# An image transformer on one core: the general PSUM banks, the lags between events and the place of the perceptron

## The chip, the cores and the metric

The program runs on one core of one Trainium2 chip. The metric is the device time of one execution in microseconds; the kernel before takes 5527.72 us, the median of three runs (5526.61 to 5533.45). The engines are named as in the profile: PE (TensorE, with PEld for its weight loads), DVE (VectorE), ACT (ScalarE), POOL (GpSimd), SP (SyncE, which issues DMAs).

## What is computed

A chain of blocks over 32 images and texts: patch embedding and four transformer layers over the 197 tokens of each image, an embedding of 77 text tokens, then over the 274 tokens together an attention, a mixture of experts, a dilated attention and a second mixture. The change touches the function that computes the transformer layers and, with other arguments, the attention over 274 tokens. A transformer layer is:

```python
for i in range(DEPTH):                                  # 4 layers, 8 heads of 16, width 128
    y = layernorm(h, ln1_w[i], ln1_b[i])
    q, k, v = heads(y @ qkv_w[i] + qkv_b[i])
    attn = softmax(q @ k.T * scale); o = attn @ v
    h = h + (o @ proj_w[i] + proj_b[i])
    y = layernorm(h, ln2_w[i], ln2_b[i])
    y = gelu(y @ fc1_w[i] + fc1_b[i])                   # 128 -> 256
    h = h + (y @ fc2_w[i] + fc2_b[i])                   # 256 -> 128
```

## The kernel before

`attention_phase` is called twice: as "vit" for the image transformer (197 tokens, groups of G = 4 images, 4 layers, with the perceptron) and as "att" for the attention over 274 tokens (groups of 2, one layer, no perceptron). In "vit" the two 128-token tiles of a head fit one PSUM bank side by side (2 x 197 of 512 columns), which the code calls `wide`; in "att" they don't.

A round is one group of images in one layer, so "vit" has 32 rounds. The residual stays in SBUF (H). All engines walk through one list of events, `order`, made by `order_of`: each event is put at a tick, the list is sorted by ticks, and each engine does its part of each event strictly in this order. Ticks have no length in time. Every image has Jb = 8 jobs (heads) of two events each: "s" (scores, L350, whose row maxima DVE takes at L594) and, later, "st" (transposed scores, L363, which ACT turns into exponentials at L480). A round begins PER = 36 ticks behind the one before: J = 32 jobs and FC_GAP = 4 ticks without st. Rounds overlap, so that near each tick stand an s of one round and an st of an earlier one.

Around the jobs each image has: "z" (first layer norm applied, ACT L445), "yT" (turned by PE L327, copied by ACT L438), "qk" (PE L333, ACT L468, then POOL cuts the result into three bf16 parts, L518 to L527), "v" (PE L338, DVE L584), "split" and "stack" (SP writes the parts to DRAM, L294, and gathers them in 12 DMAs, L304), "m" (row maxima turned by PE L372, copied by DVE L612, brought in by three DMAs, L310), two "pv" (products with the values, PE L388), "os" (accumulators copied by ACT L488), "o" (turned back by PE L397, normalised by DVE L621 and L622), "oT" (PE L407, ACT L492), "proj" (PE L413, DVE L632), and for the perceptron "z2", "y2T", "fc1" (PE L420, Gelu on ACT L499) and "fc2" (PE L427, DVE L640). Statistics and a reciprocal square root for all images of a round are on DVE ("statsA", "statsC", "rsqrt"; the last product is L576).

PSUM has eight banks. Four (SB) form a ring for s and st: the event four places later in the ring needs the bank that DVE or ACT has emptied, so PE can be two ticks ahead of them. Two (OB) hold the accumulators of pv. Two (GB) serve everything else in turn, in the order of the list: `needs` says how many an event takes (two for qk, o and fc1), and `bank_of` waits until the user before the last has been read.

The perceptron of the four images of a round is put together: fc1 of images 0 to 3 at four successive ticks, those of the FC_GAP. Gelu and exponential lie in different tables of ACT; a table is loaded ahead of the first Gelu, and a dummy exponential behind the last image's Gelu (L505) brings the other table back, so that a round has two loads.

Of the kernel before, what the change touches and what calls it, by code (L numbers as in the profile page):

```python
# [13 lines left out]
P = 128  # L14
BATCH = 32
HEADS, HD = 8, 16
SLOT = 32
# [53 lines left out]
def attention_phase(nc, tag, H, tokens, group, layers, w, ident, identb, mask_in):  # L71
# [21 lines left out]
    assert not mlp or 2 * PER + 12 > LAST_STATS  # L93
# [55 lines left out]
    with ExitStack() as ctx:  # L149
# [37 lines left out]
        OS = sb("OS", [P, 2, T])  # L187
        RD = sb("RD", [P, 2, nt, 4])
        ON = sb("ON", [P, G, nt, P])
# [18 lines left out]
        gready = [signal(f"gready{i}") for i in range(2)]  # L208
        gfree = [signal(f"gfree{i}") for i in range(2)]
        z_ready = signal("z_ready")  # L210
# [63 lines left out]
        with nc.Block(no_gpsimd_drain=True) as block:  # L274
# [39 lines left out]
            def _(e):  # L314
                for ev, k, g, j in order:
# [13 lines left out]
                    if ev == "qk":  # L329
                        e.wait_ge(yT_ready, u + 1)  # L330
                        for x in range(2):
                            bank, done = bank_of(e, (ev, k, g, x))
                            e.matmul(bank[:, 0:T], Wqk[:, lw, x * P:(x + 1) * P], yT[:, g, :],  # L333
                                     start=True, stop=True).then_inc(done, 1)
                    if ev == "v":
# [39 lines left out]
                    if ev == "pv":  # L375
                        first = j - QUAD + 1
                        if first % Jb == 0 and u > 0:

                            e.wait_ge(os_ready, u)

                        for i in range(first, j + 1):
                            b, n = suse["st", k, i]
                            e.wait_ge(sfree[b], n + 1)
                        for t in range(nt):
                            for h in range(first % Jb * HEADS // Jb, first % Jb * HEADS // Jb + 4):
                                i = first - first % Jb + (h if wide else h * nt + t)
                                at = t * T if wide else 0
                                mm = e.matmul(OB[h // 4][SLOT * (h % 4):SLOT * (h % 4 + 1), 0:T],  # L388
                                              VA[:, q, g, t, h, :], PR[:, (k * J + i) % SLOTS, at:at + T],
                                              start=(t == 0), stop=(t == nt - 1))  # L390
                        mm.then_inc(pv_done, 1)
                    if ev == "o":
                        e.wait_ge(os_ready, u + 1)
                        for x in range(2):
                            bank, done = bank_of(e, (ev, k, g, x))
                            for t in range(nt):
                                mm = e.transpose(bank[:, t * P:(t + 1) * P],  # L397
                                                 OS[:, x, geo.start[t]:geo.start[t] + P], ident[:, :])
                            mm.then_inc(done, 1)

                        e.wait_ge(done, use[ev, k, g, 1][1] + 1)
                        e.sem_inc(o_turned, 1)
# [13 lines left out]
                    if ev == "fc1":  # L416
                        e.wait_ge(y2T_ready, u + 1)
                        for x in range(2):
                            bank, done = bank_of(e, (ev, k, g, x))
                            e.matmul(bank[:, 0:T], W1[:, lw, x * P:(x + 1) * P], y2T[:, g, :],  # L420
                                     start=True, stop=True).then_inc(done, 1)
                    if ev == "fc2":
# [10 lines left out]
            def _(e):  # L433
# [16 lines left out]
                for ev, k, g, j in order:  # L450
# [12 lines left out]
                    if ev == "qk":  # L463
                        if k > 0:
                            e.wait_ge(split2, 2 * (u - G + 1))
                        for x in range(2):
                            bank, free = filled(e, (ev, k, g, x))
                            e.activation(qk32[:, g, x, :], bank[:, 0:T], ACT.Identity,  # L468
                                         bias=colsA[:, lw, x:x + 1]).then_inc(free, 1)
                        b, n = use[ev, k, g, 1]  # L470
                        e.wait_ge(gfree[b], n + 1)
# [10 lines left out]
                    if ev == "os":  # L482
                        e.wait_ge(pv_done, 2 * (u + 1))

                        if u > 0:
                            e.wait_ge(o_turned, u)
                        for x in range(2):
                            a = e.activation(OS[:, x, :], OB[x][:, 0:T], ACT.Identity)  # L488
                        a.then_inc(os_ready, 1)
                    if ev == "oT":  # L490
# [4 lines left out]
                        e.sem_inc(free, 1)  # L495
                    if ev == "fc1":
                        for x in range(2):
                            bank, free = filled(e, (ev, k, g, x))
                            e.activation(hid[:, g, x, :], bank[:, 0:T], ACT.Gelu,  # L499
                                         bias=colsA[:, lw, 6 + x:7 + x]).then_inc(free, 1)  # L500
                        b, n = use[ev, k, g, 1]
# [36 lines left out]
            def _(e):  # L538
# [21 lines left out]
                for ev, k, g, j in order:  # L560
# [56 lines left out]
                    if ev == "o":  # L617
                        for x in range(2):
                            bank, free = filled(e, (ev, k, g, x))
                            o4 = bank[:, 0:nt * P].rearrange("p (t h s) -> p t h s", t=nt, s=SLOT)  # L620
                            linked(e.reciprocal(RD[:, x, :, :], o4[:, :, :, HD]))  # L621
                            e.tensor_tensor(  # L622
                                ON[:, g, :, x * 64:(x + 1) * 64].rearrange("p t (h d) -> p t h d", d=HD),
                                o4[:, :, :, 0:HD], RD[:, x, :, :].unsqueeze(3).to_broadcast([P, nt, 4, HD]),
                                ALU.mult).then_inc(free, 1)
                        b, n = use[ev, k, g, 1]
                        e.wait_ge(gfree[b], n + 1)
                        e.sem_inc(on_ready, 1)
# [1685 lines left out]
```

## Time and profile before

| | |
|---|---|
| median of three runs | 5527.72 us |
| the profiled execution: its time, its span | 5537.36 us, 5535.2 us |
| busy over the span: PE, PEld, DVE, ACT, POOL | 76%, 54%, 64%, 40%, 43% |
| mean granted clock of TensorE over the span | 0.86 |
| stretches read: "vit" in full course, "att" in full course | 195 to 2065 us, 2450 to 2950 us |

Views of the profile used here: the busy time of each engine in a stretch (with PEclk, the granted clock as a share of 2.4 GHz, and the share of DMA); groups of instructions by line (busy time, mean ns of one, idle time of the engine just before them and what ended it); who waited for whom; one line's instructions with the starts of the first and the last; and the timeline, where instructions of one kind that follow each other are merged. Of PE, weight loads (PEld) and products (PE) are told apart; fp32 products come as several instructions.

### The profile page before, as it was taken

To read this page: it belongs to the slowest core of one execution; us is meant where nothing else is said; L and a number is where in the kernel's file an instruction comes from. 1 tells how busy PE (TensorE), PEld (TensorE's weight loads), DVE (VectorE), ACT (ScalarE), POOL (GpSimd) and SP (SyncE) were. 2 spreads that over 40 slices of the span, in tenths; PEclk is the share of its full clock that TensorE was granted. 3 is DMA by queue.
4 is the path that set the end of the run, shared out by engine and by line. 5 is a ranking of instruction groups with operands and counts; after the bars stand their busy time and mean duration, and the time that the engine had idled before them with its cause. 6 is when DMAs were issued, how large, how long until landed. Compare 5 with 4: busy or idle time off the path is not lost. (4 is left out here: it accounts for less than half of the span.)

```text
span 5535.2 us, 99650 instructions
## 1 busy us (share of the span) xinstructions
PE 4201.7 (76%) x31045; PEld 2976.9 (54%) x31045; DVE 3540.1 (64%) x11340; ACT 2192.7 (40%) x5283; POOL 2356.6 (43%) x2960
## 2 busy tenths in 40 slices
PE   9588788788887881388885779777999999993460
PEld 8355555555555551244443469654666666662460
DVE  3666666666666665577774743477888888885332
ACT  1366666666666661255553546431111111110120
POOL 2232332333333221122220766664666666675547
PEclk9788988988889895588887889898999999995685
DMA  6322222222222220322224222222000000003332
GB/s 194 75 65 63 61 65 67 62 64 69 60 65 63 59 52 21 90 66 57 63 59 130 88 67 71 64 76 53 5 5 4 5 5 4 5 5 97 92 111 77
DMA packets 506465, 333.07 MB, mean 60 GB/s; under 512 B 263041, under 2 KB 465233, under 8 KB 503393
## 3 DMA queue, kind: packets, MB, share of 16 engines
q1 hardware_dynamic: 483489, 284.71, 20.0%
q0 software_dynamic: 20224, 41.00, 2.6%
q8 instruction: 258, 4.23, 0.3%
q14 instruction: 254, 2.08, 0.1%
q10 hardware_dynamic: 2240, 1.05, 0.1%
HBM read 208.37 MB, written 116.52 MB: 59 GB/s over the span
## 5 line engine op out<-in xcount | busy, mean ns | idle before, releaser
L594 DVE TENSOR_REDUCE vit_Mx<-vit_ps 128x2 f32<-128x394 f32 x1024 | 568.4, 567 | 456.5 <-PE vit_ps L350 420.1
L1713 PE MATMUL dil_ps<-dil_AT,dil_spread 128*128 128x274 f32 (+9 forms) x2496 | 704.7, 394 | 46.1 <-DVE dil_AV L1876 42.9
L518 POOL CAST vit_parts<-vit_qk 128x197 bf16<-128x197 f32 x256 | 82.1, 351 | 1264.3 <-ACTq L472 1224.3
L1775 POOL TENSOR_TENSOR dil_AV<-dil_AV 128x548 f32<-128x548 f32 (+8 forms) x288 | 402.2, 1397 | 459.3 <-DVE dil_AV L1876 454.8
L480 ACT ACTIVATE vit_PR<-vit_ps 128x394 f32<-128x394 f32 x1024 | 485.2, 498 | 269.6 <-PE vit_ps L363 231.6
L1713 PEld LDWEIGHTS dil_ps<-dil_AT,dil_spread 128*128 128x128 f32 x2496 | 425.6, 191 | 251.0 <-issue 133.1
L1876 DVE TENSOR_TENSOR dil_AV<-dil_ps,dil_vpad 128x274 f32<-128x274 f32 (+9 forms) x1248 | 473.9, 410 | 118.0 <-PE dil_ps L1713 103.3
L1844 DVE TENSOR_TENSOR dil_PR<-dil_q,dil_kpad 128x1096 f32<-128x1096 f32 (+5 forms) x416 | 459.9, 1125 | 3.5 <-ACT dil_kpad L1742 3.1
L350 PE MATMUL vit_ps<-vit_KS,vit_QS 96*128 96x197 bf16 x2048 | 368.7, 265 | 55.6 <-DVE vit_Mx L594 39.4
L594 DVE TENSOR_REDUCE att_Mx<-att_ps 128x1 f32<-128x274 f32 x768 | 314.4, 439 | 125.6 <-PE att_ps L350 99.7
L363 PE MATMUL vit_ps<-vit_QS,vit_KS 99*128 99x197 bf16 x2048 | 365.7, 265 | 28.5 <-PE vit_ps L397 9.4
L912 POOL DMA_INDIRECT moe_zs<-moe_Z,moe_slot x276 | 265.2, 961 | 246.5 <-DVE moe_slot L1274 163.2
L480 ACT ACTIVATE att_PR<-att_ps 128x274 f32<-128x274 f32 x768 | 286.0, 401 | 158.2 <-PE att_ps L363 131.0
L1781 POOL TENSOR_TENSOR dil_AV<-dil_AV 128x274 f32<-128x274 f32 (+4 forms) x320 | 323.0, 1009 | 25.1
L940 POOL DMA_INDIRECT moe_Z<-moe_ys,moe_slot x276 | 263.5, 955 | 103.2 <-issue 82.6
L350 PE MATMUL att_ps<-att_KS,att_QS 96*128 96x274 bf16 x768 | 235.3, 315 | 80.4 <-DVE att_Mx L594 70.8
L445 ACT ACTIVATE vit_Z<-H,vit_nm,vit_rs 128x128 f32<-128x128 f32 x512 | 224.2, 488 | 144.7 <-DVE vit_nm L576 129.5
L363 PEld LDWEIGHTS vit_ps<-vit_QS,vit_KS 99*128 99x128 bf16 x2048 | 178.7, 103 | 154.8 <-issue 123.5
L518 POOL CAST att_parts<-att_qk 128x274 bf16<-128x274 f32 x64 | 24.6, 414 | 536.8 <-ACTq L472 536.8
L388 PE MATMUL vit_ps<-vit_PR,vit_VA 128*32 128x197 f32 x4096 | 246.7, 362 | 0.0
L350 PEld LDWEIGHTS vit_ps<-vit_KS,vit_QS 96*128 96x128 bf16 x2048 | 187.1, 104 | 107.9 <-DVE vit_Mx L594 47.9
L363 PE MATMUL att_ps<-att_QS,att_KS 99*128 99x274 bf16 x768 | 229.3, 308 | 16.1 <-ACT att_PR L480 8.3
(324 smaller groups left out, 9524.0 us busy)
## 6 DMA issues: line engine op xcount, KB each, us to landing
vit_scr<-vit_parts SPq DMA_DIRECT2D x128, 295.5 KB, 2.5
vit_QS<-vit_scr SPq DMA_DIRECT2D x768, 49.2 KB, 2.4
vit_KS<-vit_scr SPq DMA_DIRECT2D x768, 49.2 KB, 2.4
emb_XI<-in_x SPq DMA_DIRECT2D x16, 1182.0 KB, 8.5
att_scr<-att_parts SPq DMA_DIRECT2D x32, 411.0 KB, 2.8
att_QS<-att_scr SPq DMA_DIRECT2D x192, 68.5 KB, 2.7
att_KS<-att_scr SPq DMA_DIRECT2D x192, 68.5 KB, 3.1
moe_xs<-moe_zs SPq DMA_DIRECT2D x152, 64.0 KB, 1.8
```

The lines of the kernel that those rows point to most:

```text
L350: mm = e.matmul(SB[b][:, i * T:(i + 1) * T], QS[0:96, q, g, h, geo.start[t]:geo.start[t] + P], KS[0:96, q, g, h, :], start=True, stop=True)
L363: mm = e.matmul(SB[b][:, i * T:(i + 1) * T], KS[0:99, q, g, h, geo.start[t]:geo.start[t] + P], QS[0:99, q, g, h, :], start=True, stop=True)
L388: mm = e.matmul(OB[h // 4][SLOT * (h % 4):SLOT * (h % 4 + 1), 0:T], VA[:, q, g, t, h, :], PR[:, (k * J + i) % SLOTS, at:at + T], start=(t ...
L480: e.activation(PR[:, i % SLOTS, :], SB[b][:, 0:JW], ACT.Exp, scale=HD ** -0.5)\
L594: e.tensor_reduce(Mx[:, g, ts[0]:ts[-1] + 1, h], SB[b][:, 0:JW].rearrange("p (t k) -> p t k", k=T), AX.X, ALU.max).then_inc(sfree[b], 1)
L912: e.indirect_dma_start(zs, bass.IndirectOffsetOnAxis(ap=slot[0:n, t, k:k + 1], axis=0), Z[0:n, s % ZR, t - s * SG, :], None).then_inc(scat ...
L940: e.indirect_dma_start(YG[0:n, g % YGR, i // 2, k, :], None, ys, bass.IndirectOffsetOnAxis(ap=slot[0:n, t, k:k + 1], axis=0))\
L1713: e.matmul(BB[j % BBS][:, c:T], spread[:, FOUR * gr + slot, :], AT[:, g % 2, s, c:T], start=True, stop=True).then_inc(b_ready, 1)
L1775: e.tensor_tensor(pairs[:, :, 0, c:T], pairs[:, :, 0, c:T], pairs[:, :, 1, c:T], ALU.add)\
L1781: e.tensor_tensor(av[:, 0, c:T], av[:, 0, c:T], av[:, 2, c:T], ALU.add).then_inc(quad_ready, 1)
L1844: ins = e.tensor_tensor(buf[:, x:x + n, c:T], qg[:, c:T].unsqueeze(1).to_broadcast([P, n, T - c]), windows(kpad, g % RING, o, n, step, c), ...
L1876: e.tensor_tensor(AV[:, quad % AVS, i % FOUR, c:T], BB[j % BBS][:, c:T], vpad[:, g % RING, at + c:at + T], ALU.mult).then_inc(av_ready, 1)
```

## The change

The list: FC_GAP becomes 0, so a round begins every 32 ticks. Places of events are shifted, mostly by one or two ticks back; z2, y2T, fc1 and fc2 are now spaced by Jb ticks from image to image. The banks, in "vit" only: both accumulators share bank 4 and three general banks are left; qk and o take one bank, as fc1 does. The Gelu of every image is followed by the dummy exponential. The two accumulators are copied by one instruction, and DVE normalises o with one reciprocal and one product. In "att" only the list changes (its FC_GAP was 0 already).

```diff
-    FC_GAP = 4 if mlp else 0
+    FC_GAP = 0
...
-    LAST_STATS = FIRST_ST + J + PV_LAG + 8
+    LAST_STATS = FIRST_ST + J + PV_LAG + 10
...
-                put(at - PER + 16, "z", k, g, 0)
+                put(at - PER + 22, "z", k, g, 0)
                 put(at, "yT", k, g, 0)
-                put(at + 1, "qk", k, g, 0)
-                put(at + 2, "v", k, g, 0)
-                put(at + 6, "split", k, g, 0)
-                put(at + 8, "stack", k, g, 0)
+                put(at + 2, "qk", k, g, 0)
+                put(at + 3, "v", k, g, 0)
+                put(at + 7, "split", k, g, 0)
+                put(at + 9, "stack", k, g, 0)
...
-                put(r + FIRST_S + (g + 1) * Jb + 2, "m", k, g, 0)
+                put(r + FIRST_S + (g + 1) * Jb + 3, "m", k, g, 0)
...
-                put(end + 1, "o", k, g, 0)
-                put(end + 4, "oT", k, g, 0)
-                put(end + 6, "proj", k, g, 0)
+                put(end + 2, "o", k, g, 0)
+                put(end + 5, "oT", k, g, 0)
+                put(end + 8, "proj", k, g, 0)
                 if mlp:
                     c = r + LAST_STATS
-                    put(end + 8, "statsC", k, g, 0)
-                    put(c + 3 + 2 * g, "z2", k, g, 0)
-                    put(c + 6 + 3 * g, "y2T", k, g, 0)
-                    put(r + FIRST_ST + J + PER + g, "fc1", k, g, 0)
-                    put(r + FIRST_ST + J + PER + 5 + 2 * g, "fc2", k, g, 0)
+                    put(end + 10, "statsC", k, g, 0)
+                    put(c + 5 + Jb * g, "z2", k, g, 0)
+                    put(c + 9 + Jb * g, "y2T", k, g, 0)
+                    put(c + 14 + Jb * g, "fc1", k, g, 0)
+                    put(c + 18 + Jb * g, "fc2", k, g, 0)
         for k in range(N + 3):
-            put((k - 1) * PER + 12, "rsqrt", k, 0, 0)
+            put((k - 1) * PER + 18, "rsqrt", k, 0, 0)
...
-    needs = {"yT": 1, "qk": 2, "v": 1, "m": 1, "o": 2, "oT": 1, "proj": 1, "y2T": 1, "fc1": 2, "fc2": 1}
+    two = 1 if wide else 2
+    NGB = 3 if wide else 2
+    needs = {"yT": 1, "qk": two, "v": 1, "m": 1, "o": two, "oT": 1, "proj": 1, "y2T": 1, "fc1": 1, "fc2": 1}
...
-            use[ev, k, g, i] = (uses % 2, uses // 2)
+            use[ev, k, g, i] = (uses % NGB, uses // NGB)
...
-        SB, OB, GB = banks[0:4], banks[4:6], banks[6:8]
+        SB, GB = banks[0:4], banks[8 - NGB:8]
+        OB = [banks[4][:, 0:T], banks[4][:, 2 * P:2 * P + T]] if wide else [banks[4][:, 0:T], banks[5][:, 0:T]]
...
-                        for x in range(2):
-                            a = e.activation(OS[:, x, :], OB[x][:, 0:T], ACT.Identity)
+                        if wide:
+                            a = e.activation(OS[:, :, :], banks[4].rearrange("p (x t) -> p x t", x=2)[:, :, 0:T],
+                                             ACT.Identity)
...
-                        if g == G - 1:
+                        if g < G:
                             e.activation(table[:, 1:2], table[:, 0:1], ACT.Exp)
...
+                        if wide:
+                            bank, free = filled(e, (ev, k, g, 0))
+                            o4 = bank[:, :].rearrange("p (i s) -> p i s", s=SLOT)
+                            linked(e.reciprocal(RD[:, :], o4[:, :, HD]))
+                            e.tensor_tensor(ON[:, g, :, :].rearrange("p t (i d) -> p (t i) d", d=HD), o4[:, :, 0:HD],
+                                            RD[:, :].unsqueeze(2).to_broadcast([P, 8 * nt, HD]), ALU.mult)\
+                                .then_inc(free, 1)
```

The other lines of the diff carry the single bank through PE's and ACT's parts of qk, o and fc1: the second half goes to columns behind the first, and the semaphore is raised once, by the second half.

## Rows read from the trace of the kernel before

**Rows 1.** Busy time of each engine and granted clock, image transformer.
```profile
195.00:2065.00 1870.00, 1502.29 (x12509) 1052.53 (x12507) 1189.35 (x4133) 1165.76 (x2702) 575.33 (x1116) 0.88 0.27 64
```

**Rows 2.** The line of the dummy exponential: count, durations, first and last start.
```profile
L505 ACT ACT_TABLE_LOAD  x30: 1283/1283/1283, 312.9 to 2040.3; - x30
L505 ACT ACTIVATE vit_table<-vit_table x30: 202/203/204, 314.2 to 2041.6; 128x1 f32<-128x1 f32 x30
```

**Rows 3.** Who waited for whom, 1140 to 1610 us: total, times, longest (us).
```profile
DVE vit_Mx L594 <- PE vit_ps L350: 105.3, 63, 5.6
...
ACT vit_Z L445 <- DVE vit_nm L576: 23.9, 8, 3.3
...
PE vit_ps L397 <- ACT vit_OS L488: 20.8, 8, 2.6
...
PE vit_ps L372 <- ACT vit_hid L499: 14.9, 8, 1.9
...
PE vit_ps L372 <- DVE H L640: 14.1, 8, 1.9
```

**Rows 4.** Timeline around a round's first fc1: start, duration; idle before in brackets.
```profile
1256.35 0.71 PEld L420 LDWEIGHTS vit_ps<-vit_y2T,vit_W 128*128 128x128 f32 x4
...
1256.84 0.50 ACT L480 ACTIVATE vit_PR<-vit_ps 128x394 f32<-128x394 f32 x1 [0.17 <-ACT vit_OT L492]
1257.36 1.28 ACT L499 ACT_TABLE_LOAD   x1
1258.65 0.74 ACT L499 ACTIVATE vit_hid<-vit_ps,vit_colsA 128x197 f32<-128x197 f32 x2
...
1259.23 0.27 PE L372 MATMUL vit_ps<-identb,vit_Mp 128*24 128x128 bf16 x2 [1.86 <-ACT vit_hid L499]
```

**Rows 5.** Busy time and clock of two neighbouring stretches (columns as rows 1).
```profile
1246.79:1256.35 9.56, 8.80 (x107) 6.20 (x106) 7.30 (x23) 6.35 (x16) 4.59 (x9) 1.00 0.19 56
1256.35:1269.00 12.65, 10.16 (x63) 6.68 (x61) 5.81 (x21) 7.62 (x17) 3.93 (x8) 0.87 0.23 46
```

**Rows 6.** Weight loads by line, 1246.79 to 1256.35 us.
```profile
L350 PEld LDWEIGHTS vit_ps<-vit_KS,vit_QS 96*128 96x128 bf16 x20 | 1.6, 98 | 1.0 <-DVE vit_Mx L594 0.5 <-issue 0.5
L363 PEld LDWEIGHTS vit_ps<-vit_QS,vit_KS 99*128 99x128 bf16 x20 | 1.6, 98 | 1.3 <-issue 1.3
L388 PEld LDWEIGHTS vit_ps<-vit_PR,vit_VA 128*32 128x32 f32 x48 | 1.3, 109 | 0.7 <-issue 0.5
...
L407 PEld LDWEIGHTS vit_ps<-ident,vit_ON 128*128 128x128 f32 x4 | 0.5, 141 | 0.0
```

**Rows 7.** Timeline of weight loads where PE hardly waits.
```profile
1218.67 0.65 PEld L333 LDWEIGHTS vit_ps<-vit_yT,vit_Wqk 128*128 128x128 f32 x4
1219.56 0.49 PEld L388 LDWEIGHTS vit_ps<-vit_PR,vit_VA 128*32 128x32 f32 x16 [0.23 <-issue]
1220.37 0.12 PEld L363 LDWEIGHTS vit_ps<-vit_QS,vit_KS 99*128 99x128 bf16 x2 [0.31 <-issue]
...
1221.09 0.97 PEld L427 LDWEIGHTS vit_ps<-vit_W,vit_hid 128*128 128x128 f32 x8
1221.98 0.21 PEld L363 LDWEIGHTS vit_ps<-vit_QS,vit_KS 99*128 99x128 bf16 x2
...
1222.36 0.18 PEld L363 LDWEIGHTS vit_ps<-vit_QS,vit_KS 99*128 99x128 bf16 x2
```

**Rows 8.** DVE's groups of the normalisation of o, 1140 to 1610 us.
```profile
L622 DVE TENSOR_TENSOR vit_ON<-vit_ps,vit_RD 128x128 f32<-128x128 f32 x62 | 18.1, 291 | 2.1
...
L621 DVE RECIPROCAL vit_RD<-vit_ps 128x8 f32<-128x8 f32 x62 | 12.3, 199 | 1.2 <-PE vit_ps L397 0.4
```

**Rows 9.** What SP's queue waited for, 1140 to 1610 us.
```profile
SPq L310 <- DVE vit_MT L612: 125.6, 23, 7.8
```

**Rows 10.** What PE waited for in "att", 2450 to 2950 us.
```profile
PE att_ps L350 <- DVE att_Mx L594: 51.4, 78, 2.0
```

More of the change, by code:

```diff
@@ L88, in attention_phase @@
     FIRST_S = 18 if wide else 26
-    FC_GAP = 4 if mlp else 0
+    FC_GAP = 0
     PER = J + FC_GAP
     FIRST_ST = PER + (4 if wide else 14)
-    LAST_STATS = FIRST_ST + J + PV_LAG + 8
-    assert not mlp or 2 * PER + 12 > LAST_STATS
+    LAST_STATS = FIRST_ST + J + PV_LAG + 10
+    assert not mlp or 2 * PER + 18 > LAST_STATS
     def order_of():
@@ L187, in attention_phase @@
         OS = sb("OS", [P, 2, T])
-        RD = sb("RD", [P, 2, nt, 4])
+        RD = sb("RD", [P, 8 * nt])
         ON = sb("ON", [P, G, nt, P])
@@ L203, in attention_phase @@
         banks = [ctx.enter_context(nc.psum_tensor(f"{tag}_ps{i}", [P, 512], F32)) for i in range(8)]
-        SB, OB, GB = banks[0:4], banks[4:6], banks[6:8]
+        SB, GB = banks[0:4], banks[8 - NGB:8]
+        OB = [banks[4][:, 0:T], banks[4][:, 2 * P:2 * P + T]] if wide else [banks[4][:, 0:T], banks[5][:, 0:T]]
         scr = nc.dram_tensor(f"{tag}_scr", (G, P, 2, 3, T), BF16).ap()
-        gready = [signal(f"gready{i}") for i in range(2)]
-        gfree = [signal(f"gfree{i}") for i in range(2)]
+        gready = [signal(f"gready{i}") for i in range(NGB)]
+        gfree = [signal(f"gfree{i}") for i in range(NGB)]
         z_ready = signal("z_ready")
@@ L331, in _ @@
                         for x in range(2):
-                            bank, done = bank_of(e, (ev, k, g, x))
-                            e.matmul(bank[:, 0:T], Wqk[:, lw, x * P:(x + 1) * P], yT[:, g, :],
-                                     start=True, stop=True).then_inc(done, 1)
+                            if x < two:
+                                bank, done = bank_of(e, (ev, k, g, x))
+                            at = x * T if wide else 0
+                            mm = e.matmul(bank[:, at:at + T], Wqk[:, lw, x * P:(x + 1) * P], yT[:, g, :],
+                                          start=True, stop=True)
+                            if x == 1 or not wide:
+                                mm.then_inc(done, 1)
                     if ev == "v":
@@ L394, in _ @@
                         for x in range(2):
-                            bank, done = bank_of(e, (ev, k, g, x))
+                            if x < two:
+                                bank, done = bank_of(e, (ev, k, g, x))
                             for t in range(nt):
[L397 to L401, printed above, removed]
+                                at = (2 * t + x) * P if wide else t * P
+                                mm = e.transpose(bank[:, at:at + P], OS[:, x, geo.start[t]:geo.start[t] + P],
+                                                 ident[:, :])
+                            if x == 1 or not wide:
+                                mm.then_inc(done, 1)
+                        e.wait_ge(done, use[ev, k, g, two - 1][1] + 1)
                         e.sem_inc(o_turned, 1)
@@ L417, in _ @@
                         e.wait_ge(y2T_ready, u + 1)
+                        bank, done = bank_of(e, (ev, k, g, 0))
                         for x in range(2):
-                            bank, done = bank_of(e, (ev, k, g, x))
-                            e.matmul(bank[:, 0:T], W1[:, lw, x * P:(x + 1) * P], y2T[:, g, :],
-                                     start=True, stop=True).then_inc(done, 1)
+                            mm = e.matmul(bank[:, x * T:(x + 1) * T], W1[:, lw, x * P:(x + 1) * P], y2T[:, g, :],
+                                          start=True, stop=True)
+                        mm.then_inc(done, 1)
                     if ev == "fc2":
@@ L466, in _ @@
                         for x in range(2):
[L467 to L470, printed above, removed]
+                            if x < two:
+                                bank, free = filled(e, (ev, k, g, x))
+                            at = x * T if wide else 0
+                            a = e.activation(qk32[:, g, x, :], bank[:, at:at + T], ACT.Identity,
+                                             bias=colsA[:, lw, x:x + 1])
+                            if x == 1 or not wide:
+                                a.then_inc(free, 1)
+                        b, n = use[ev, k, g, two - 1]
                         e.wait_ge(gfree[b], n + 1)
@@ L486, in _ @@
                             e.wait_ge(o_turned, u)
-                        for x in range(2):
-                            a = e.activation(OS[:, x, :], OB[x][:, 0:T], ACT.Identity)
+                        if wide:
+                            a = e.activation(OS[:, :, :], banks[4].rearrange("p (x t) -> p x t", x=2)[:, :, 0:T],
+                                             ACT.Identity)
+                        else:
+                            for x in range(2):
+                                a = e.activation(OS[:, x, :], OB[x], ACT.Identity)
                         a.then_inc(os_ready, 1)
@@ L496, in _ @@
                     if ev == "fc1":
+                        bank, free = filled(e, (ev, k, g, 0))
                         for x in range(2):
[L498 to L501, printed above, removed]
+                            a = e.activation(hid[:, g, x, :], bank[:, x * T:(x + 1) * T], ACT.Gelu,
+                                             bias=colsA[:, lw, 6 + x:7 + x])
+                        a.then_inc(free, 1)
+                        b, n = use[ev, k, g, 0]
                         e.wait_ge(gfree[b], n + 1)
                         e.sem_inc(hid_ready, 1)
-                        if g == G - 1:
+                        if g < G:
                             e.activation(table[:, 1:2], table[:, 0:1], ACT.Exp)
@@ L617, in _ @@
                     if ev == "o":
-                        for x in range(2):
+                        if wide:
+                            bank, free = filled(e, (ev, k, g, 0))
+                            o4 = bank[:, :].rearrange("p (i s) -> p i s", s=SLOT)
[3 more added lines that the diff above has]
+                                .then_inc(free, 1)
+                        for x in range(0 if wide else 2):
                             bank, free = filled(e, (ev, k, g, x))
+                            rd = RD[:, x * 4 * nt:(x + 1) * 4 * nt].rearrange("p (t h) -> p t h", t=nt)
                             o4 = bank[:, 0:nt * P].rearrange("p (t h s) -> p t h s", t=nt, s=SLOT)
-                            linked(e.reciprocal(RD[:, x, :, :], o4[:, :, :, HD]))
+                            linked(e.reciprocal(rd, o4[:, :, :, HD]))
                             e.tensor_tensor(
                                 ON[:, g, :, x * 64:(x + 1) * 64].rearrange("p t (h d) -> p t h d", d=HD),
-                                o4[:, :, :, 0:HD], RD[:, x, :, :].unsqueeze(3).to_broadcast([P, nt, 4, HD]),
+                                o4[:, :, :, 0:HD], rd.unsqueeze(3).to_broadcast([P, nt, 4, HD]),
                                 ALU.mult).then_inc(free, 1)
-                        b, n = use[ev, k, g, 1]
+                        b, n = use[ev, k, g, two - 1]
                         e.wait_ge(gfree[b], n + 1)
```

2 lines of the change are left out of this document (1 added, 1 removed).

## Prediction

> **What bounds the kernel now.** I read the page's busy shares first, then the stretches of the image transformer and of the all-token attention, then who waited for whom, then single stretches of the timeline. The image transformer takes 195 to 2065 us of the span. In it no engine is full: PE is busy for 1502 of 1870 us, DVE for 1189, ACT for 1166 [rows 1]. So the time is set by waits between engines, in a program where each engine takes its events strictly in the order of the list. The table load behind the last perceptron of a round (L505) marks the rounds: 30 loads lie from 312.9 to 2040.3 us, 29 steps of 59.57 us, or 14.89 us an image [rows 2]. Per round that is PE busy for 47.9 us, ACT 37.1, DVE 37.9 (each share of rows 1 times 59.57).
>
> The waits show where the rest goes. Over 470 us (7.9 rounds) PE waits 20.8 us for the accumulator copy before it can turn it (L397 behind L488), and 14.9 and 14.1 us with the turned row maxima (L372), once behind the Gelu that holds a general bank and once behind the DVE addition that holds one [rows 3]. DVE's 105.3 us behind PE's scores [rows 3] are the shadow of this. The reader is to see in the timeline what the worst place looks like: at 1256.35 PE runs fc1 of the first image, ACT reaches Gelu only at 1257.36, loads the table for 1.28 us, and PE's next product starts at 1259.23 after 1.86 us of nothing [rows 4]. Four ticks of the list then hold only fc1, with no exponential.
>
> **The change, part by part.** Durations come from the profiled execution (5537.4 us, span 5535.2); it is 9.7 us above the median of the runs shown, 5527.7.
>
> *Banks and lags (qk, o and fc1 with one bank each, three general banks, later places).* An image takes 10 general banks in place of 13, and a bank must be free after three uses, not two. The accumulator copy is followed by its turning three ticks later, not two; qk follows yT by two ticks, not one. This aims at the L397 and L372 waits. What PE can do when these waits are small is seen in 1246.79 to 1256.35 us, 9.56 us at a granted clock of 1.00 (2.4 GHz) with PE busy 8.80 [rows 5]. Of its 106 weight loads 20 are of s and 20 of st, ten ticks of two each, 48 are three pv of 16, four are two oT [rows 6]; the other 14 are one v, one proj, one o (four each) and one m. An image needs two ticks and one pv less, a third pair of such transposes (yT, y2T and oT stand for two), and qk, fc1 and fc2 on top. From starts of weight loads: a tick's s and st 0.38 us (1221.98 to 1222.36), pv 0.81 (1219.56 to 1220.37), qk 0.66 (1218.67 to 1219.56 less the idle 0.23), fc2 0.89 (1221.09 to 1221.98) [rows 7]; fc1 0.71 [rows 4]; a pair of transposes 0.25, half of the 0.5 of four loads [rows 6]. So 9.56 - 0.76 - 0.81 + 0.25 + 0.66 + 0.71 + 0.89 = 10.50 us an image, with the 0.76 us of that stretch's idle in it. I take off half of this idle for the wider lags: **10.1 us**; bounds 9.7 (all of it) and 10.5 (none).
>
> *Perceptron in each image's own place, two switches an image.* The four empty ticks go; a round has 32 ticks, each with an s and an st. The cost: eight table loads a round in place of two, 6 x (1.283 + 0.203) = 8.9 us more of ACT [rows 2], 37.1 + 8.9 = 46.0 us a round. That is under 59.57, so ACT can carry it. But ACT does fc1 in one piece: load 1.28, two Gelu 0.74 [rows 4], load 1.28, dummy 0.20, 3.5 us, and the exponential of the same tick stands behind it. Queued behind that exponential are PE's st two ticks on (the ring of four score banks), and behind st, PE's s and so DVE. In front of the ring's end PE has fc1 0.71, four score pairs of two ticks 0.76, proj 0.5 (four loads, as four of oT), yT 0.25 and o 0.4, some 2.6 us. So PE stops for between 0.9 us (3.5 - 2.6) and 4.0 us (all of the piece and the 0.50 us exponential behind it, if PE arrives with nothing in hand). Nothing below zero: the loads do no work. The nearest row, the present stop at a Gelu, says 1.86; I take **1.9 us** an image.
>
> *The clock behind the stop.* In the stretch with short waits it was 1.00; in the next, 1256.35 to 1269, it was 0.87 [rows 5], that is a quarter of the time at 1.2 GHz after the 1.86 us in which PE did nothing: 12.65 x 0.13 = 1.6 us lost. Such a stop would come once an image, so I take **1.6 us** an image; bounds 0 (shorter stops, 1.00 stays) and 3.2 (two falls an image).
>
> On the price of a switch row and rule differ. The exponential before the load starts at 1256.84 and takes 0.50, the load starts at 1257.36, and the Gelu stands right behind its end [rows 4]: 1.3 us in all. The Trainium skill, "ScalarE: Activation LUTs", section "What ACT_TABLE_LOAD costs", gives the same load but a drain of about 1.38 us with it, 2.66 us a switch. By that page of the Trainium skill ACT's piece would be 2.8 us longer; if PE's stop grew by all of it, an image would take 16.4 us and the kernel 5710 us, an estimate. The sum goes by the row.
>
> *Smaller edits.* DVE normalises o with one reciprocal and one product in place of two of each; the present ones take 0.199 and 0.291 us, 62 in 470 us [rows 8]. I cost the gain at nothing, since DVE waits for scores anyway [rows 3]; it would count (at most 0.5 us an image) only if DVE became the bound. One copy of both accumulators in place of two saves ACT about 0.1 us, inside its idle. The accumulators share a bank, but pv of the next image waits for that copy already, so no wait is added. The reciprocal square root runs four ticks ahead of both its readers; before it was two ahead of z2. ACT's 23.9 us of waits there [rows 3] should shrink, and I count them with the 0.4 above. On SP's queue split, stack and m move one tick back, and st comes 7 ticks after m, not 12. SP waited 125.6 us in 470 for the turned maxima [rows 9], so the queue has room; seven ticks at 1.7 us are 12 us, for three DMAs. Cover gone, PE would wait at st. POOL keeps its order but for one tick. The all-token attention gets the wider lags alone; what PE waits for there is DVE's maximum, 51.4 us in 500 [rows 10], which no lag touches: 0, bounds -10 and +10.
>
> *Sum.* 10.1 + 1.9 + 1.6 = 13.6 us an image, 54.4 a round, 5.17 less than 59.57. Over 30 rounds (29 steps and the last): **-155 us**. The stretch before the first perceptron has only the looser waits to win: -8 (0 to -20). The tail behind the last round has six more switches uncovered: 6 x 1.49 = +9. Together -154: 5537.4 - 154 = 5383 for a profiled execution, **5374 us** for a median.
>
> **The rivals.**
> 1. *The stop is hidden, ACT is next.* If PE goes into fc1 with two ticks in hand and the clock stays at 1.00, ACT's 46.0 us (and about 2 of its own hand-overs) set the round: 48 us, -347 - 8 + 9, **5182 us**. For it: 46.0 is the largest busy sum left. Against: ACT's copy of the accumulators must wait for pv just before, so ACT comes to fc1 late, not PE early.
> 2. *Table loads stop the ring; slower.* Mechanism: ACT's 3.5 us piece with the exponential behind it, 4.0 us, stops PE in full, and refilling the ring costs about another exponential, 0.5 us, an estimate. 10.1 + 4.5 + 1.6 = 16.2 us an image, 64.8 a round, +157 - 8 + 9, **5686 us**. It decides from a stop of 3.2 us an image (14.89 - 10.1 - 1.6). For it: today one load takes 1.86 us from PE [rows 4], and two come in each piece. Against: the ring lets PE run two ticks. The Trainium skill speaks for it in "ScalarE: Activation LUTs", section "Table sets: the hidden batching unit": batch activations by table set, and here a batch of eight Gelu is cut into four.
> 3. *The lags do nothing.* The bank waits that go may stand in front of data waits that end just as late (L397 waits for data, not for a bank), and the won gap is paid for loads: 59.5 us a round, **5527 us**. Against: the L372 waits are for banks alone.
>
> **How the numbers follow.** My forecast, 52 to 58 us a round (5300 to 5480 us), has a chance of 0.62; rival 1 has 0.17, rival 2 0.15, rival 3 0.06. 0.2%, 11 us, is about what a measurement can tell from no change. Faster: 0.62 + 0.17 = 0.79; same 0.06; slower 0.15. The range of 5170 to 5500 us takes in rival 1 and the forecast with its bounds; rivals 2 and 3 are left out, 0.21.
>
> **What would show it.** Right: 128 loads at L505 some 13.6 us apart; the L372 waits gone, the L397 waits small; a new wait of PE's st (L363) for ACT's exponential, near 1.9 us, once an image; clock near 0.9; ACT busy for 45 of 54 us. Wrong: PE's stop above 3 us an image (rival 2), a clock of 1.00 with ACT almost without idle (rival 1), SP or DVE as the releaser of most of PE's waits (a step that I cost at nothing), or a changed time in the all-token attention.

## The result and the profile after

The changed kernel takes 5487.27 us (median of four runs, 5479.66 to 5489.81) beside 5528.3 before (four runs): ratio 0.9922, 95% interval 0.9907 to 0.9936. It is faster by 41 us, where 154 were forecast.

The line of the dummy exponential (now L525) from 500 to 1500 us:

```profile
L525 ACT ACT_TABLE_LOAD  x71: 1283/1283/1283, 501.0 to 1496.5; - x71
```

Busy time and clock of the image transformer in full course, columns as [rows 1]:

```profile
1099.00:1555.00 456.00, 358.41 (x3195) 282.03 (x3194) 294.37 (x992) 348.39 (x735) 148.42 (x288) 0.87 0.28 67
```

The loads are 70 steps of 14.22 us apart, one an image: 56.9 us a round. The kernel before has 59.75 in the same stretch, 15 steps of one round (59.57 over all of [rows 2]):

```profile
L505 ACT ACT_TABLE_LOAD  x16: 1283/1283/1283, 552.0 to 1448.3; - x16
```

The forecast was 54.4. ACT is now busy for 76% of the time, PE for 79%. Who waited for whom in the same 456 us (32 images):

```profile
...
PE vit_ps L406 <- ACT vit_hid L518: 50.5, 31, 1.9
...
PE vit_ps L370 <- ACT vit_PR L495: 39.3, 31, 1.3
...
PE vit_ps L379 <- DVE H L668: 6.3, 6, 1.3
```

Beside [rows 3] the wait for the accumulator copy is gone and those of the row maxima are down from 29.0 to 6.3 us, as forecast. Two new waits of PE, one of each per image, are more than the one of 1.9 us that was forecast: 50.5 / 31 = 1.63 us at o (L406) and 39.3 / 31 = 1.27 us at st (L370), 2.9 us. The timeline shows them in one image, where [rows 4] had one:

```profile
1222.67 0.88 ACT L456 ACTIVATE vit_Z<-H,vit_nm,vit_rs 128x128 f32<-128x128 f32 x2
...
1223.57 1.28 ACT L518 ACT_TABLE_LOAD   x1
...
1224.86 0.74 ACT L518 ACTIVATE vit_hid<-vit_ps,vit_colsA 128x197 f32<-128x197 f32 x2
...
1225.70 1.28 ACT L525 ACT_TABLE_LOAD   x1
...
1225.75 0.63 PE L406 MATMUL vit_ps<-ident,vit_OS 128*128 128x128 f32 x4 [1.67 <-ACT vit_hid L518]
...
1227.11 0.87 ACT L495 ACTIVATE vit_PR<-vit_ps 128x394 f32<-128x394 f32 x2
...
1227.64 0.35 PE L370 MATMUL vit_ps<-vit_QS,vit_KS 99*128 99x197 bf16 x2 [1.27 <-ACT vit_PR L495]
```

ACT's piece runs from 1223.57 to 1227.11, 3.54 us (forecast 3.5). The event o takes the bank that fc1 used three uses before, so PE stands there until Gelu is done; at st it stands until the exponential behind the second load.

The second surprise is the attention over 274 tokens. DVE's row maxima there, first and last start, in the kernel before and, below, in the changed one:

```profile
L594 DVE TENSOR_REDUCE att_Mx<-att_ps x768: 429/443/445, 2295.8 to 2956.8; 128x1 f32<-128x274 f32 x192
```

```profile
L614 DVE TENSOR_REDUCE att_Mx<-att_ps x768: 429/443/445, 2210.6 to 2902.5; 128x1 f32<-128x274 f32 x192
```

661.0 us became 691.9. From the first to the last instruction the image transformer went from 1971 to 1885 us and this attention from 732 to 758, the rest by under 3 us: 86 won, 26 given back. (The profiled executions lie 9 us above the median before and 8 below it after, so the phases show 58 us where the medians show 41.)

### The profile page after: what moved, and what is told of

Same layout as the page of the kernel before. It is cut to its first block and busy times, and to the rows that moved or that the text cites. A ratio compares the mean times of both kernels' runs of the same rounds, so it can differ in the third digit from the quotient of the medians.

```text
span 5477.8 us, 99540 instructions
## 1 busy us (share of the span) xinstructions
PE 4094.9 (75%) x31045; PEld 3044.1 (56%) x31045; DVE 3501.6 (64%) x11084; ACT 2380.9 (43%) x5443; POOL 2357.5 (43%) x2960
## 5 line engine op out<-in xcount | busy, mean ns | idle before, releaser
L370 PE MATMUL vit_ps<-vit_QS,vit_KS 99*128 99x197 bf16 x2048 | 375.2, 268 | 157.1 <-ACT vit_PR L495 155.5
L370 PEld LDWEIGHTS vit_ps<-vit_QS,vit_KS 99*128 99x128 bf16 x2048 | 173.4, 102 | 303.4 <-ACT vit_PR L495 186.5
L395 PE MATMUL vit_ps<-vit_PR,vit_VA 128*32 128x197 f32 x4096 | 285.5, 407 | 3.7 <-ACT vit_PR L495 3.6
L370 PE MATMUL att_ps<-att_QS,att_KS 99*128 99x274 bf16 x768 | 234.0, 315 | 42.5 <-ACT att_PR L495 31.8
L357 PEld LDWEIGHTS vit_ps<-vit_KS,vit_QS 96*128 96x128 bf16 x2048 | 198.4, 107 | 56.1 <-DMA vit_KS<-vit_scr 26.7
```

Source lines behind the costliest of these rows:

```text
L357: mm = e.matmul(SB[b][:, i * T:(i + 1) * T], QS[0:96, q, g, h, geo.start[t]:geo.start[t] + P], KS[0:96, q, g, h, :], start=True, stop=True)
L370: mm = e.matmul(SB[b][:, i * T:(i + 1) * T], KS[0:99, q, g, h, geo.start[t]:geo.start[t] + P], QS[0:99, q, g, h, :], start=True, stop=True)
```

## The experiments

Rounds below are worked out from the starts of the dummy exponential's loads between 500 and 1500 us; where there are none, from PE's loads of s (64 a round). x1 leaves the image transformer of the changed kernel as it is and has 57.2 us a round where that has 56.9, so differences of this size say nothing.

**x1, the second attention's list as before.**

```diff
-                put(at - PER + 22, "z", k, g, 0)
+                put(at - PER + (22 if wide else 16), "z", k, g, 0)
...
-            put((k - 1) * PER + 18, "rsqrt", k, 0, 0)
+            put((k - 1) * PER + (18 if wide else 12), "rsqrt", k, 0, 0)
```

The same was done for qk, v, split, stack, m, o, oT and proj.

> Edit: in the attention over 274 tokens alone, every event goes back to its old tick; the image transformer is that of the changed kernel. Theory A (the later ticks cost the second attention the 26 us by which its stretch grew, 732 to 758 us): that stretch is back at 732 +- 4 us, and the kernel is about 25 us under the changed one, ratio to before near 0.988. Theory B (the growth is not from the list, but from how the phase happens to start or from the clock): the stretch stays near 758 us and the ratio at 0.992.

Ratio 0.9842 (0.9825 to 0.9858), 5449.35 us; the attention from first to last instruction is 724 us. That is more than theory A asked for (732 +- 4, and 25 us under the changed kernel, where there are 38), and in its direction: the later ticks cost time in this call.

**x2, no table loads.**

```diff
-                            a = e.activation(hid[:, g, x, :], bank[:, x * T:(x + 1) * T], ACT.Gelu,
+                            a = e.activation(hid[:, g, x, :], bank[:, x * T:(x + 1) * T], ACT.Identity,
...
-                        if g < G:
-                            e.activation(table[:, 1:2], table[:, 0:1], ACT.Exp)
```

> Edit: in the changed kernel Gelu is replaced by Identity and the dummy exponential goes, so no table is loaded in the image transformer (Gelu itself is left out of the computation). Theory A (each image's ACT piece of two loads stops PE twice, 1.63 us at the turning of o for a bank and 1.27 us at st for the exponential, and the clock falls after it): both waits go, the clock is 0.95 or more, a round falls from 57.2 to 42 to 48 us, the kernel to 5000 to 5200 us. Theory B (the loads are mostly hidden and the time is the sum of hand-overs): a round stays over 54 us, the kernel over 5380 us.

5100.56 us, ratio 0.9214 (0.9196 to 0.9231). PE's loads of s from 500 to 1500 us:

```profile
L357 PEld LDWEIGHTS vit_ps<-vit_KS,vit_QS x1440: 95/98/153, 501.0 to 1499.0; 96*128 96x128 bf16 x180
```

The busy times of 800 to 1400 us:

```profile
800.00:1400.00 600.00, 537.56 (x5418) 429.59 (x5417) 503.37 (x1676) 445.40 (x1086) 251.92 (x488) 0.97 0.37 86
```

998.0 us for 1439 / 64 = 22.5 rounds: 44.4 us a round, 11.1 an image, with the clock at 0.97 in place of 0.87. Theory A. The loads, with the dummy exponentials, cost 56.9 - 44.4 = 12.5 us a round, 3.1 an image. And without them an image takes 11.1, not the 10.1 of the prediction: PE is busy for 90% of this stretch and DVE for 84%, and PE stands for 62.4 us of the 600, 1.16 an image. The largest part is the turning of the row maxima behind DVE's addition, a wait that [rows 3] had too:

```profile
PE vit_ps L379 <- DVE H L666: 28.8, 14, 3.2
```

**x3, perceptrons together, on the new banks and later ticks.**

```diff
-    FC_GAP = 0
+    FC_GAP = 4 if mlp else 0
...
-                    put(c + 5 + Jb * g, "z2", k, g, 0)
-                    put(c + 9 + Jb * g, "y2T", k, g, 0)
-                    put(c + 14 + Jb * g, "fc1", k, g, 0)
-                    put(c + 18 + Jb * g, "fc2", k, g, 0)
+                    put(c + 7 + 2 * g, "z2", k, g, 0)
+                    put(c + 10 + 3 * g, "y2T", k, g, 0)
+                    put(r + FIRST_ST + J + PER + g, "fc1", k, g, 0)
+                    put(r + FIRST_ST + J + PER + 5 + 2 * g, "fc2", k, g, 0)
...
-                        if g < G:
+                        if g == G - 1:
```

> Edit: banks, single copies and wider lags as in the changed kernel, but the perceptrons of a round are together again at four successive ticks with two table loads a round and FC_GAP 4 (z2 and y2T one tick later than before, behind the later reciprocal square root). Theory A (the piece with two loads costs 2.9 us of PE waits and some 1.8 us of clock in each image, so four of them a round cost more than one block): a round of 52 to 55 us, the kernel 60 to 140 us under the changed one, 5350 to 5430 us. Theory B (what the change wins, it wins by giving each perceptron its own place; banks and lags do little alone): a round of 58 to 60 us, the kernel at 5490 to 5530 us.

5261.83 us, ratio 0.9509 (0.9493 to 0.9525), more than theory A had hoped for: with the perceptron's place and its switches undone, the kernel is 225 us under the changed one. The round is 49.7 us by the loads of the dummy exponential from 500 to 1500 us (19 steps):

```profile
L525 ACT ACT_TABLE_LOAD  x20: 1283/1283/1283, 546.2 to 1490.4; - x20
```

The busy times of 800 to 1400 us:

```profile
800.00:1400.00 600.00, 504.08 (x4826) 382.62 (x4829) 447.23 (x1502) 432.17 (x999) 222.70 (x432) 0.95 0.33 76
```

**x4, fc1 two ticks earlier.**

```diff
-                    put(c + 14 + Jb * g, "fc1", k, g, 0)
+                    put(c + 12 + Jb * g, "fc1", k, g, 0)
```

> Edit: in the changed kernel fc1 stands two ticks earlier (c + 12 in place of c + 14), ahead of z2, the copy of the accumulators and z on ACT, and its bank is reused by yT, not by o. Theory A (PE is stopped because ACT comes to fc1 late, behind those three, and because o takes fc1's bank two ticks later): the 1.63 us wait of o goes, the wait of st stays near 1.1 us, a round falls to 49 to 53 us, the kernel to 5280 to 5400 us. Theory B (ACT's 3.5 us piece costs the same wherever it stands, as the ring of score banks is two ticks deep): the round stays within 1 us of 57.2, the kernel within 20 us of 5487.

A miss for theory A: 5528.44 us, ratio 0.9984 (0.9975 to 0.9994), 57.6 us a round. The wait of o is gone, but that of st took its place, 102.3 us over 42 images (2.4 us), and POOL now waits for z2 (123.2 us). Theory B holds for the round; the kernel is 41 us over the changed one, beyond its 20. The largest wait of PE from 800 to 1400 us:

```profile
PE vit_ps L370 <- ACT vit_PR L495: 102.3, 82, 2.0
```

**y3, proj ahead of fc1**, so that o no longer takes fc1's bank. (In the second attention only qk, v, split, stack and m were late.) PE's largest wait of 800 to 1400 us stands behind the expectation.

```diff
-                put(end + 8, "proj", k, g, 0)
+                put(end + (7 if wide else 6), "proj", k, g, 0)
```

> Edit: in the changed kernel proj stands one tick earlier, ahead of fc1, so that o takes the bank of proj and y2T that of fc1; in the second attention o, oT, proj, z and the reciprocal square root are at their old ticks and qk, v, split, stack and m at the later ones. Theory A (ACT's piece is the stop; the 1.63 us that o waits for fc1's bank is only the first part of it, the ring would stop PE anyway): that wait goes, the wait of st for the exponential grows from 1.27 to 2 to 3 us an image, the round stays within 1.5 us of 57. Theory B (the bank wait adds to the ring's): the round falls to 50 to 53 us. For the second attention: if the later qk and v are what it lost by, its stretch is over 750 us; if not, at 724 to 735 us.

```profile
PE vit_ps L370 <- ACT vit_PR L495: 131.1, 40, 3.4
```

One wait of 3.3 us in place of two that sum to 2.9; 59.6 us a round (66 steps in 983.0 us, four a round), 2.7 worse, beyond theory A's 1.5, and the kernel takes 5533.4 us, 0.9995 (0.9986 to 1.0005). With x4: it is ACT's piece that stops PE; at which wait the stop shows is a matter of the order. Theory B, that the bank wait adds to the ring's, falls.

**z3, loads doubled.**

```diff
                             e.activation(table[:, 1:2], table[:, 0:1], ACT.Exp)
+                            if mlp:
+                                e.activation(table[:, 2:3], table[:, 0:1], ACT.Gelu)
+                                e.activation(table[:, 3:4], table[:, 0:1], ACT.Exp)
```

> Edit: the changed kernel with a second dummy Gelu and a second dummy exponential behind each image's dummy exponential, so 16 table loads a round in place of eight. Theory A (a load in this place is paid in full: 3.16 us a pair and image): 3.0 to 3.6 us an image more, 69 to 71.5 us a round, the kernel at 5840 to 5930 us. Theory B (part of a load is hidden by the ring, or PE is stopped already and more is nearly free): under 6 us a round more, the kernel under 5680 us.

The dummy exponential's line from 500 to 1500 us:

```profile
L525 ACT ACT_TABLE_LOAD  x56: 1283/1283/1283, 501.1 to 1486.3; - x56
```

The largest wait of PE from 800 to 1400 us:

```profile
PE vit_ps L370 <- ACT vit_PR L495: 141.0, 33, 4.3
```

5950.17 us, ratio 1.0753 (1.0737 to 1.077), a little beyond theory A. 17.91 us an image, 3.7 more, for 2 x (1.283 + 0.203) = 2.97 us of work: the wait of st grows from 1.27 to 4.27 us, by the length of the added piece, and the clock falls to 0.79. Nothing of a load added in this place is hidden.

**y2, two images to a switch** (in the second attention only o, oT and proj were late), and **y1, four images to a switch without empty ticks.**

```diff
+                    put(c + 14 + Jb * (g | 1), "fc1", k, g, 0)
+                    put(c + 18 + Jb * (g | 1) + 2 * (g % 2), "fc2", k, g, 0)
...
+                        if g % 2 == 1:
```

```diff
+                    put(c + 3 + 2 * g, "z2", k, g, 0)
+                    put(c + 6 + 3 * g, "y2T", k, g, 0)
+                    put(c + 19, "fc1", k, g, 0)
+                    put(c + 23 + 2 * g, "fc2", k, g, 0)
...
+                        if g == G - 1:
```

> Edit: in the changed kernel the fc1 of two images stand at one tick, so there are two pairs of table loads a round in place of four; in the second attention qk, v, split, stack, m, z and the reciprocal square root are at their old ticks, and o, oT and proj at the later ones. Theory A (3.16 us for each pair of loads): 44.35 + 6.3 = 50.7 us a round, 49.5 to 52. Theory B (what counts is the length of ACT's block, which grows with two images in it): 53 us a round or more. For the second attention: if the later o, oT and proj are what it lost by, its stretch stays over 750 us; if not, it is at 724 to 735 us.

> Edit: the changed kernel's banks and lags and its round of 32 ticks, but the four fc1 of a round at one tick (c + 19), so with one pair of table loads a round and no empty ticks; z2 and y2T of the four images close together; the second attention's list as before. Theory A (each pair of loads costs a round 3.16 us, from 57.0 with four pairs and 44.35 with none): 44.35 + 3.16 = 47.5 us a round, 46 to 49.5, and the kernel at 5130 to 5230 us. Theory B (one block of four fc1 with 5.8 us of ACT stops PE so long that leaving out the empty ticks wins nothing): 49.7 us a round or more, the kernel at 5225 to 5280 us.

y2: 51.2 us a round, 5274.45 us, ratio 0.9529 (0.9513 to 0.9545). y1, with the second attention's list as before: 49.7 us a round, 5205.85 us, ratio 0.9403 (0.9388 to 0.9419), the fastest kernel of the study that computes everything. The loads of the dummy exponential from 500 to 1500 us, y2 (39 steps of half a round) and y1 (19 of a round):

```profile
L525 ACT ACT_TABLE_LOAD  x40: 1283/1283/1283, 500.4 to 1498.0; - x40
```

```profile
L525 ACT ACT_TABLE_LOAD  x20: 1283/1283/1283, 538.1 to 1481.7; - x20
```

With none (x2), one, two and four pairs of loads a round takes 44.4, 49.7, 51.2 and 56.9 us. That isn't 3.16 us for each pair: the first costs 5.3. It comes with a block of eight Gelu, which may be why; this was not tested alone. So theory B holds for y1's round, though its kernel time lies where theory A had it (the second attention's list, 38 us under the changed kernel's time in x1, is part of that), and theory A for y2's.

**z1, y1 with z2, y2T, fc1 and fc2 two ticks later**: `put(c + 5 + 2 * g, "z2")`, `c + 8 + 3 * g`, `c + 21` and `c + 25 + 2 * g` for the others.

> Edit: the kernel with the four fc1 of a round at one tick (49.6 us a round), with z2, y2T, fc1 and fc2 two ticks later, since ACT waited there 3.6 us a round for DVE's reciprocal square root. Theory A (that wait stops the ring and can be taken away): 47 to 48.8 us a round, the kernel at 5145 to 5190 us. Theory B (ACT would wait for PE instead): 49.1 us a round or more, 5190 to 5225 us.

```profile
L525 ACT ACT_TABLE_LOAD  x20: 1283/1283/1283, 499.3 to 1472.1; - x20
```

A miss: 51.2 us a round, 5265.94 us, 60 us over y1 and above theory B's range, too. ACT's wait for DVE's square root only fell from 42.9 to 30.1 us in 600, and PE's waits at st rose from 25.5 to 35.1. Which tick is right for the block stays open. Its place is worth 1.5 us a round here, as much as lies between one pair of loads (y1) and two (y2), so from these runs one cannot tell what the second pair costs.

**y4, banks alone, and z2, later ticks alone**, both with the perceptrons together as before. y4 is the old `order_of` with FC_GAP 4 on the new banks; z2 is x3's list on the old ones (late in the second attention: z and the square root).

> Edit: the list of the kernel before, all of it, with the changed kernel's banks and single copies alone. The kernel with banks and later ticks but the perceptrons together had 49.7 us a round. Theory A (the banks are most of that gain, as the waits for general banks were the ones to go): 51 to 54 us a round, the kernel at 5290 to 5390 us. Theory B (without the later ticks the data waits stand where the bank waits were): 57 us a round or more, the kernel over 5450 us.

> Edit: the banks of the kernel before (two accumulators, two general banks, two banks for qk, o and fc1), perceptrons together with four empty ticks, and the later ticks of the changed kernel in the image transformer; in the second attention only z and the reciprocal square root are later. Theory A (the two general banks bind, whatever the lags): 57 to 60 us a round, the kernel at 5430 to 5560 us. Theory B (wider lags relieve the waits as well as banks do): 54 us a round or less. For the second attention: if z and the reciprocal square root alone are what it lost by, its stretch is over 750 us; if no single group of ticks is, 720 to 735 us.

y4: 51.7 us a round, 5277.69 us, ratio 0.9529 (0.9513 to 0.9545). z2: 58.2 us, 5506.03 us, ratio 0.9949 (0.9934 to 0.9965). Theory A in both, though y4's time is 12 us under its range: the banks won 8 us a round, the later ticks some 1.5. The loads of the dummy exponential from 500 to 1500 us, y4 (19 steps of a round) and z2 (16):

```profile
L525 ACT ACT_TABLE_LOAD  x20: 1283/1283/1283, 510.4 to 1492.6; - x20
```

```profile
L505 ACT ACT_TABLE_LOAD  x17: 1283/1283/1283, 541.5 to 1472.9; - x17
```

The two edits take away different waits. In y4 the waits of the turned row maxima for a bank are gone, but PE still waits for the accumulator copy, from 800 to 1400 us:

```profile
PE vit_ps L406 <- ACT vit_OS L503: 28.9, 11, 2.6
```

The kernel before has 26.0 us of it in this stretch; in x3, with the later ticks on the same banks, it is gone.

**z4, the changed kernel's list and switches on the old banks.**

> Edit: the list of the changed kernel, with its four pairs of table loads a round, on the banks of the kernel before. Theory A (banks win their 8 us a round in either arrangement of the perceptrons): 63 to 67 us a round, the kernel at 5660 to 5790 us. Theory B (bank waits came from the block of four fc1 with two banks each; spread out, two general banks do): 57 to 60 us a round, the kernel at 5480 to 5570 us.

```profile
L505 ACT ACT_TABLE_LOAD  x62: 1283/1283/1283, 503.2 to 1496.1; - x62
```

65.1 us a round (61 steps, four a round), 5747.08 us, ratio 1.0376 (1.0358 to 1.0394): theory A. Put together, us a round (later ticks in all but the first row and y4's):

| | two general banks | three |
|---|---|---|
| old ticks, perceptrons together | 59.75 (before) | 51.7 (y4) |
| later ticks, together | 58.2 (z2) | 49.7 (x3) |
| later ticks, each in its place | 65.1 (z4) | 56.9 (after) |

The banks give 8.1 to 8.5 us in each row, the later ticks 1.5 to 2.0, and the place with its switches costs 6.9 to 7.2, in either column. They add up. That the place is dear because of its loads is seen in x2, which has 44.4 us there without them.

The column "three" holds more than the third general bank: one bank for both accumulators, one for qk, o and fc1 each, and the single copy and normalisation. These were not run apart. From before to y4 DVE's busy time went from 37.8 to 37.0 us a round and ACT's from 37.4 to 36.2, and in y4 both are idle for over a quarter of the time; that the banks and not the shorter work are most of the 8 us is argued from this, not shown.

*The second attention's groups of ticks.* First to last instruction: all at old ticks 719 to 732 us (before, x1, y1, y4, z1), all late 758 to 770 (after and the others on its list); o, oT and proj late 731 (y2), qk to m late 723 (y3), z and the square root late 745 (z2). So z with the square root is about half of the loss, and no other group alone shows any. What makes up the rest was not separated. Nor was the wait: in 600 us there (2300 to 2900 before, 2215 to 2815 after) PE waits for DVE's maximum as before, 67.2 and 65.4 us, while its wait of st for ACT's exponential goes from 6.7 to 25.7; but y2 has 36.7 us of it (2032 to 2632), and its stretch is not longer.

## Why the prediction was right and wrong

*Direction and mechanism were right.* The round is set by waits; in the changed kernel the L397 wait is gone and those of L372 nearly so; ACT's piece is 3.5 us; PE's stop fell between the bounds of 0.9 and 4.0 us, and the clock stayed below 1.00. Rival 2 needed a stop over 3.2 us; there are 2.9. Rival 1 (stop hidden) is refuted by the two waits, rival 3 (the lags do nothing, as data waits stand behind the bank waits) by y4 and x3: 8 us a round with the banks alone, 2.0 more with the later ticks. The direction held with little room: banks and later ticks win 10 us a round, the place with its switches loses 7.2 of them.

*The size was wrong by 113 us, by two terms of the sum.*

1. **"10.1 us an image" for banks and lags was too low.** x2 is the kernel without the loads, and it takes 11.1. The stretch of 9.56 us from which I scaled showed PE at its best, and I took half of its idle off besides: 0.38 us of idle were left, and x2 has 1.16. The other 0.2 is busy time, 9.94 us for 9.74, in part perhaps from the clock, 0.97 and not 1.00. The waits of row maxima for a bank, which I let go, are the largest part of that idle. DVE's 37.9 us a round stood in the rows, 9.5 an image, and should have warned me that 10.1 leaves DVE hardly any waits.
2. **"0" for the attention over 274 tokens, bounds -10 and +10, was +26** in the traces, 34 beside x1's, and 38 us between the medians of the changed kernel and x1. I argued from the one wait that no lag touches. That wait did stay, and I left out what later events put elsewhere; which wait costs the time stays open. A changed time there was one of my signs of being wrong, and it came.

The stop was sized at 1.9 us and measured at 2.9. I took it from a place where the piece has one load and put it on a piece with two. I also left out that o must wait for the bank of fc1, but that is not what made it longer: y3 is without that wait, and its stop is 3.3. The clock term was 1.6; 13% of 14.22 us at the mean of 0.87 is 1.85. Yet stop and clock together, forecast at 3.5, cost 3.1 by x2: PE stands for 3.0 us an image with the loads and 1.2 without, and is busy for 11.2 and 9.9. So some 1 us of the stop takes the place of waits that are there anyway. That 3.5 and 3.1 are near each other is luck: two terms too small, and an overlap that I did not count. An image: 11.1 + 3.1 = 14.2 in place of 10.1 + 3.5 = 13.6; over 30 rounds 0.6 x 4 x 30 = 72 us. With the 26 to 38 of the attention that leaves 3 to 15 of the 113 unexplained.

Two smaller slips: six more loads a round come with three more dummy exponentials, not six, so ACT's 8.9 us should have been 8.3 (ACT is busy for 43.5 us a round, 46.0 were forecast); and the four ticks of FC_GAP do not hold only fc1, but by the list also an s each and the yT, qk and v of the next round's first image. Leaving these ticks out won nothing that shows: y1 without them and x3 with them both have 49.7 us a round (z2 to fc2 stand at other ticks in them, too).

*What the sum hid.* It never priced the place against the alternative on the same banks. In it the loads stood as 3.5 us an image against "four empty ticks"; x3 against after shows that the place and its switches cost 7.2 us a round, some 225 us, most of what the banks had won (y4: ratio 0.9529, some 260 us). With one and two switches back and forth a round takes 49.7 and 51.2 us, with four 56.9. The Trainium skill ("ScalarE: Activation LUTs", section "Table sets: the hidden batching unit") has the rule to batch activation calls by table set, which I kept as a rival's argument. The step to four switches bears it out here; between one and two these runs do not tell, as z1 has 51.2 with one. The Trainium skill gives a switch as 2.66 us, a drain of 1.38 us in it ("ScalarE: Activation LUTs", section "What ACT_TABLE_LOAD costs"). The trace does not agree: z3 adds two loads and two dummies an image, and the wait of st grows by 3.0 us, the 2.97 of the rows.

## What to carry to other kernels

In this pipeline, where every engine follows one list, the longest indivisible piece of one engine stops the others once it is longer than what the ring of buffers lets them do meanwhile; moving the piece (x4), or freeing one of the things that wait for it (y3), only moved the stop to the next waiter. Before a batch is split to fill empty places, price the fixed cost that every part brings, against the batch kept whole on the same other edits. Where a list serves two calls, read both.

## What was not expected of the hardware

PE's clock fell with the stops: with the same work a round it was granted 0.97 of 2.4 GHz without loads, 0.95 and 0.91 with one block a round (x3, y1), 0.87 with a stop of 2.9 us in each image and 0.79 with 5.9 (z3: 4.27 at st, 1.6 at o), so a stop costs more than its length: z3's image grew by 3.7 us for 3.0 us of added waiting, and PE's busy time an image went from 11.2 to 11.7 us (z3: busy for 393.5 of 600 us). The busy share alone does not tell the clock: from 800 to 1400 us PE is busy for 470.8 of 600 us in z2 at 0.91, and for 476.6 in x4 at 0.86.
